# A decoder layer on one core: GpSimd takes the last pass of VectorE's exponentials, and six key tiles of a unit instead of five go that way

## The chip, the cores and the metric

The kernel runs on one core of a Trainium2 chip. Five engines work side by side: TensorE (PE: matmuls, and PEld, its weight loads), VectorE (DVE), ScalarE (ACT), GpSimd (POOL) and SyncE (SP, which here only issues DMAs). They order each other by semaphores. The metric is the device time of one execution in microseconds.

## The reference, cut to what matters

The layer is a gated linear attention block, a cross attention over 6404 context rows and a mixture of experts, each followed by a layer norm. The change concerns the softmax of the cross attention (16 heads of 8 dimensions, 1024 query rows):

```python
q = _split_heads(query @ Wq + bq)
k = _split_heads(key @ Wk + bk)
v = _split_heads(value @ Wv + bv)
logits = jnp.einsum('bhqd,bhkd->bhqk', q, k) / jnp.sqrt(jnp.float32(DH))
logits = logits + mask * -1000000000.0
attn = jax.nn.softmax(logits, axis=-1)
out = jnp.einsum('bhqk,bhkd->bhqd', attn, v)
```

There are 16 x 1024 x 6404 exponentials to be computed, and these, not the matmuls around them, are the large part of the elementwise work.

## The kernel before, in words

**Stages.** First the keys and values of the context are made (to about 62 us in the trace), then the gated linear attention for two blocks of 512 rows (to about 240 us). The cross attention runs from 244 to about 945 us, and the output projection and the experts follow.

**Units and tiles.** The cross attention is cut into `UNITS` = 8 units (two blocks of 512 queries times four groups of four heads). A unit goes over `KT` = 51 tiles of 128 keys. A key tile has two half steps, a = 0 and 1, each of two heads. PE writes the scores of a half step (`scores`, L1174, two matmuls) into one of three pairs of PSUM banks, in the order of the table `steps`. An engine turns these 128x1024 scores into exponentials in SBUF. Then PE multiplies the exponentials of the whole tile by the values (`sums`, L1186, four heads), in the order of the table `turns`. The scores of half step n may be written only when half step n-3 has been read by its engine (`consumed`).

**Who computes the exponentials.** In each unit, 46 tiles (`N_ACT`) go to ACT: one activation of 128x1024 per half step (L559), into a ring of four tiles, `prob`. Five tiles (`N_DVE`) go to DVE. It has no exponential, so `exp_step` builds it from bits and a polynomial in seven passes over 128x1024:

- L863: scale and clamp the scores from PSUM and write them as integers, `ebits` (in the area named `shared`);
- L866: take the mantissa, to `emant` (in the area named `state`);
- L867: keep only the exponent in `ebits`, in place;
- L870, L871, L872: three multiply-add passes of the polynomial, into `epoly`;
- L873: add the constant term and multiply by the power of two in `ebits`. Its end counts up `dve_exp`.

`epoly` holds exactly one tile: one half for a = 0 and one for a = 1. So L870 waits for `p_free`, the end of PE's sums over the tile that was in it before.

**Order.** DVE, ACT and PE each go through a program order that is fixed when the kernel is built. `DVE_STEPS` lists at which of the unit's 102 positions a half step is one of DVE's: from 12 on, every ninth. `DVE_SUMS` lists after which turn PE sums such a tile. PE runs up to `AHEAD` = 7 score positions ahead of the tile that it sums.

**The end of a unit.** `normalise` (L847, L849, L852) waits for the unit's last sums, copies them, has PE spread the denominators (L1206), and multiplies by the reciprocal. It stands in DVE's order between the last half step of a unit and the first of the next.

**POOL.** In the cross attention it has one instruction: it clears `wox` (L454) once the scores of seven units are written. SP waits for that before it loads the weights of the last stages. After it come four small `rsqrt` steps (L425).

## Time and profile before

| | us |
|---|---|
| median of 3 runs | 1031.09 (1030.63 to 1033.13) |
| profiled execution, its own time | 1032.72 |
| its span, from first to last instruction | 1030.6 |
| ACT busy | 775.5 (75%) |
| DVE busy | 820.4 (80%) |
| PE busy | 880.5 (85%) |
| POOL busy | 76.4 (7%) |

The profile's page gives busy times of engines over the whole span. A timeline lists instructions with their start and length; a view by stretches gives each engine's busy time in a window. Where a row says "idle before", the engine did nothing in that time, and the name behind the arrow is what released it. Each instruction carries the line of the kernel that wrote it.

### The profile page before, as it was taken

Reading aid. Unit: us, or ns where it says so; the run is one execution under the profiler, and the core shown is the slowest. Engines: PE = TensorE matmul, PEld = TensorE weight load, DVE = VectorE, ACT = ScalarE, POOL = GpSimd, SP = SyncE. Lnnn points to the kernel's source line nnn. Section 1 sums busy time; section 2 is a strip of 40 time slices with the busy share of each in tenths; the row PEclk is TensorE's granted clock in tenths of the full one; section 3 lists DMA queues with packets and bytes.
Section 4 is the critical chain, followed back from the end, with each engine's and each line's share of the span. In section 5 each row is a group of like instructions: output and inputs, shape, how many; then the busy total and the mean of one; then the engine's idle time right before and its main releaser. Section 6 shows DMA issues by size and latency. Waiting matters only on the chain.

```text
span 1030.6 us, 14503 instructions
## 1 busy us (share of the span) xinstructions
PE 880.5 (85%) x5769; PEld 252.6 (25%) x5769; DVE 820.4 (80%) x972; ACT 775.5 (75%) x910; POOL 76.4 (7%) x81
## 2 busy tenths in 40 slices
PE   5766556745999999999999999999999999998796
PEld 3424423530111111111111111111111111114453
DVE  5666447533998899799799989979979997998676
ACT  2336116215999999999999999999999999993211
POOL 3753113110000000000000000000000000000000
PEclk9987758666999999999999999999999999999799
DMA  7243011004300500410240040031024002000000
GB/s 272 99 113 94 0 32 21 1 0 88 98 1 13 81 6 1 69 31 2 34 66 1 10 87 3 1 62 37 1 32 67 1 1 79 2 1 1 1 1 21
DMA packets 20571, 39.44 MB, mean 38 GB/s; under 512 B 3158, under 2 KB 17624, under 8 KB 18824
## 3 DMA queue, kind: packets, MB, share of 16 engines
q1 hardware_dynamic: 20500, 38.48, 17.1%
q8 instruction: 47, 0.77, 0.3%
q14 instruction: 24, 0.20, 0.1%
HBM read 32.01 MB, written 6.46 MB: 37 GB/s over the span
## 4 chain that ended last, share of the span: by engine, by line
DVE 46%; PE 25%; ACT 15%; issue 8%; POOL 3%; DMA 3%; SPq 0%; POOLq 0%; DVEq 0%; ACTq 0%
ACT prob L559 13%; DVE shared L863 8%; PE ps L1186 8%; DVE epoly L871 5%; DVE epoly L873 5%; DVE epoly L872 5%; PE ps L1174 5%; DVE epoly L870 5%; DVE state L866 3%; DVE shared L867 3%; PE ps L1044 2%; DMA k_dram<-shared 2%; DVE shared L849 2%; DVE prob L725 1%; POOL rs L425 1%
## 5 line engine op out<-in xcount | busy, mean ns | idle before, releaser
L559 ACT ACTIVATE prob<-ps 128x1024 f32<-128x1024 f32 x736 | 686.2, 1043 | 13.3 <-PE ps L1174 12.0
L1186 PE MATMUL ps<-prob,vaug 128*9 128x512 f32 x2944 | 385.7, 596 | 0.0
L1174 PE MATMUL ps<-qaug,kbuf 64*128 64x512 bf16 x1632 | 286.0, 387 | 34.4 <-DVE shared L863 12.2
L1174 PEld LDWEIGHTS ps<-qaug,kbuf 64*128 64x128 bf16 x1632 | 67.1, 93 | 448.7 <-ACT prob L559 385.0
L863 DVE TENSOR_SCALAR shared<-ps 128x1024 int32<-128x1024 f32 x80 | 97.9, 1224 | 15.7 <-PE ps L1174 13.3
L873 DVE SCALAR_TENSOR_TENSOR epoly<-epoly,shared 128x1024 f32<-128x1024 f32 x80 | 98.0, 1225 | 2.8
L871 DVE SCALAR_TENSOR_TENSOR epoly<-epoly,state 128x1024 f32<-128x1024 f32 x80 | 98.0, 1225 | 2.7
L872 DVE SCALAR_TENSOR_TENSOR epoly<-epoly,state 128x1024 f32<-128x1024 f32 x80 | 98.0, 1225 | 2.7
L870 DVE SCALAR_TENSOR_TENSOR epoly<-state 128x1024 f32<-128x1024 f32 x80 | 97.5, 1219 | 0.0
L1186 PEld LDWEIGHTS ps<-prob,vaug 128*9 128x9 f32 x2944 | 43.8, 88 | 116.5 <-issue 96.8
L1044 PE MATMUL ps<-osb,kbuf 128*128 128x256 f32 x112 | 40.6, 532 | 24.3 <-ACT osb L516 21.6
L867 DVE TENSOR_SCALAR shared<-shared 128x1024 int32<-128x1024 int32 x80 | 55.6, 695 | 2.7
L866 DVE TENSOR_SCALAR state<-shared 128x1024 int32<-128x1024 int32 x80 | 55.5, 694 | 2.7
L454 POOL MEMSET kbuf<- 128x512 f32 x1 | 0.5, 525 | 623.1 <-PE ps L1174 623.1
L575 ACT ACTIVATE prob<-ps 128x512 f32<-128x512 f32 x18 | 10.8, 597 | 47.5 <-PE ps L1256 47.5
L1186 PE MATMUL ps<-epoly,vaug 128*9 128x512 f32 x320 | 41.8, 595 | 0.7 <-DVE epoly L873 0.7
L849 DVE RECIPROCAL shared<-ps 128x512 f32<-128x512 f32 x8 | 26.9, 3358 | 16.4 <-PE ps L1206 16.4
L725 DVE COPY_PREDICATED prob<-lmask,ps 128x1024 f32<-128x1024 uint16 x14 | 22.4, 1598 | 21.3 <-PE ps L1044 21.3
L475 ACT ACTIVATE kbuf<-ps,kbias 128x384 f32<-128x384 f32 x17 | 9.9, 581 | 37.4 <-POOL kbuf L414 17.0
L1044 PEld LDWEIGHTS ps<-osb,kbuf 128*128 128x128 f32 x112 | 28.9, 269 | 35.5 <-ACT osb L516 27.3
L516 ACT ACTIVATE osb<-kbuf 32x256 f32<-32x256 f32 x56 | 23.0, 411 | 17.5 <-DVE kbuf L714 17.0
L971 PE MATMUL ps<-kbuf,xw 128*128 128x384 f32 x34 | 18.3, 639 | 14.0 <-DMA kbuf<-in_ctxT 8.5
(193 smaller groups left out, 606.2 us busy)
## 6 DMA issues: line engine op xcount, KB each, us to landing
kbuf<-k_dram SPq DMA_DIRECT2D x96, 204.0 KB
k_dram<-shared SPq DMA_DIRECT2D x17, 288.0 KB, 2.3
qaug<-q_dram SPq DMA_DIRECT2D x24, 64.0 KB
kbuf<-in_c_krows SPq DMA_DIRECT2D x8, 165.8 KB
kbuf<-in_ctxT SPq DMA_DIRECT2D x1, 960.0 KB, 8.0
...
```

Of the source, the lines that this page charges most:

```text
L559: act.activation(prob[:, i % RING, 2 * a:2 * a + 2, :], ps[:, 2 * (n % 3):2 * (n % 3) + 2, :], ACT.Exp, scale=1.0 / LOG2).then_inc(s("act_ ...
L849: dve.reciprocal(rden[:, :], ps[:, 6 + u % 2, :]).then_inc(s("rden"), 1)
L863: dve.tensor_scalar(bits, ps[:, 2 * (n % 3):2 * (n % 3) + 2, :], EXP_BIAS, 0.0, ALU.add, ALU.max)\
L866: link(dve.tensor_scalar(mant.bitcast(I32), bits, MANTISSA, ONE_BITS, ALU.bitwise_and, ALU.bitwise_or))
L867: dve.tensor_scalar(bits, bits, EXPONENT, None, ALU.bitwise_and)
L870: link(dve.scalar_tensor_tensor(poly, mant, POLY[3] / POLY[4], mant, ALU.add, ALU.mult))
L871: link(dve.scalar_tensor_tensor(poly, poly, POLY[2] / POLY[4], mant, ALU.add, ALU.mult))
L872: link(dve.scalar_tensor_tensor(poly, poly, POLY[1] / POLY[4], mant, ALU.add, ALU.mult))
L873: dve.scalar_tensor_tensor(poly, poly, POLY[0] / POLY[4], bits.bitcast(F32), ALU.add, ALU.mult)\
L1044: ins = mm(ps[:, 2 * (lv % 2) + c // 2, 256 * (c % 2):256 * (c % 2) + 256], k_l[:, lv % 2, P * c:P * c + P], qx[:, lv % 2, :, P // 2 * c:P ...
L1174: ins = mm(ps[:, 2 * (n % 3) + i, :], kbuf[half(i), u % 2, a, t * P:t * P + P], qaug[half(i), 2 * u + a, :], start=True, stop=True)
L1186: ins = mm(ps[32 * h:32 * h + DH + 1, 6 + u % 2, :], vaug[:, t, u % NHG * HG + h, :], mine, start=first, stop=last, skip_group_check=True)
```

## The change

POOL takes over the last pass of each of DVE's half steps, as two instructions, since it has none that adds and multiplies at once: a `tensor_scalar` that adds the constant term to `epoly` in place, and a `tensor_tensor` that multiplies by the exponent bits. DVE now signals `dve_poly` after its sixth pass, POOL signals `far_exp` after the product, and PE waits for `far_exp` before it sums such a tile. `ebits` gets a second buffer, in the area of `xT`. And `N_DVE` goes from 5 to 6: ACT has 45 tiles per unit, DVE and POOL 6, and the two tables are spaced anew.

```diff
-N_DVE = 5
+N_DVE = 6
 N_ACT = KT - N_DVE
-DVE_STEPS = tuple(12 + 9 * j for j in range(2 * N_DVE))
-DVE_SUMS = tuple((DVE_STEPS[2 * j + 1] + 5) // 2 for j in range(N_DVE))
+DVE_STEPS = tuple(12 + 15 * j // 2 for j in range(2 * N_DVE))
+DVE_SUMS = tuple((DVE_STEPS[2 * j + 1] + 7) // 2 for j in range(N_DVE))
...
-        ebits = carve(2, TB).bitcast(I32)
+        ebits0 = carve(2, TB).bitcast(I32)
...
+        ebits = [ebits0, xT[:, :].rearrange("p (h t) -> p h t", h=2).bitcast(I32)]
...
-            pool.wait_ge(s("scores"), (UNITS - 1) * NS)
-            pool.memset(wox[:, :, :], 0.0).then_inc(s("wox_zero"), 1)
+            for i in range(UNITS * 2 * N_DVE):
+                if i == (UNITS - 1) * 2 * N_DVE:
+                    pool.wait_ge(s("scores"), (UNITS - 1) * NS)
+                    pool.memset(wox[:, :, :], 0.0).then_inc(s("wox_zero"), 1)
+                poly = epoly[:, 2 * (i % 2):2 * (i % 2) + 2, :]
+                pool.wait_ge(s("dve_poly"), i + 1)
+                link(pool.tensor_scalar(poly, poly, POLY[0] / POLY[4], None, ALU.add))
+                pool.tensor_tensor(poly, poly, ebits[i % 2].bitcast(F32), ALU.mult).then_inc(s("far_exp"), 1)
...
-                bits, mant, poly = ebits[:, :, :], emant, epoly[:, 2 * a:2 * a + 2, :]
+                bits, mant, poly = ebits[i % 2], emant, epoly[:, 2 * a:2 * a + 2, :]
                 if i:
-                    dve.wait_ge(s("dve_exp"), i)
+                    dve.wait_ge(s("dve_poly"), i)
+                if i >= 2:
+                    dve.wait_ge(s("far_exp"), i - 1)
...
-                link(dve.scalar_tensor_tensor(poly, poly, POLY[1] / POLY[4], mant, ALU.add, ALU.mult))
-                dve.scalar_tensor_tensor(poly, poly, POLY[0] / POLY[4], bits.bitcast(F32), ALU.add, ALU.mult)\
-                    .then_inc(s("dve_exp"), 1)
+                dve.scalar_tensor_tensor(poly, poly, POLY[1] / POLY[4], mant, ALU.add, ALU.mult)\
+                    .then_inc(s("dve_poly"), 1)
...
-                    pe.wait_ge(s("dve_exp"), 2 * (u * N_DVE + t - N_ACT) + 2)
+                    pe.wait_ge(s("far_exp"), 2 * (u * N_DVE + t - N_ACT) + 2)
```

VectorE's row before, the first tile's second half step and the start of the next tile. `shared` holds the bits, `state` the mantissa, `epoly` the polynomial; the word in brackets is the semaphore waited for:

```order
L863 TENSOR_SCALAR shared<-ps 128x1024 [waits scores,dve_exp]
L866 TENSOR_SCALAR state<-shared 128x1024 [waits dve_bits]
L867 TENSOR_SCALAR shared<-shared 128x1024 [waits dve_order]
L870 SCALAR_TENSOR_TENSOR epoly<-state 128x1024
L871 SCALAR_TENSOR_TENSOR epoly<-epoly,state 128x1024 [waits dve_order]
L872 SCALAR_TENSOR_TENSOR epoly<-epoly,state 128x1024 [waits dve_order]
L873 SCALAR_TENSOR_TENSOR epoly<-epoly,shared 128x1024 [waits dve_order]
L863 TENSOR_SCALAR shared<-ps 128x1024 [waits scores,dve_exp]
L866 TENSOR_SCALAR state<-shared 128x1024 [waits dve_bits]
L867 TENSOR_SCALAR shared<-shared 128x1024 [waits dve_order]
L870 SCALAR_TENSOR_TENSOR epoly<-state 128x1024 [waits p_free]
```

VectorE's row after, the same place (its lines are numbered nine higher there):

```order
L872 TENSOR_SCALAR xT<-ps 128x1024 [waits scores,dve_poly]
L875 TENSOR_SCALAR state<-xT 128x1024 [waits dve_bits]
L876 TENSOR_SCALAR xT<-xT 128x1024 [waits dve_order]
L879 SCALAR_TENSOR_TENSOR epoly<-state 128x1024
L880 SCALAR_TENSOR_TENSOR epoly<-epoly,state 128x1024 [waits dve_order]
L881 SCALAR_TENSOR_TENSOR epoly<-epoly,state 128x1024 [waits dve_order]
L872 TENSOR_SCALAR shared<-ps 128x1024 [waits scores,far_exp,dve_poly]
L875 TENSOR_SCALAR state<-shared 128x1024 [waits dve_bits]
L876 TENSOR_SCALAR shared<-shared 128x1024 [waits dve_order]
L879 SCALAR_TENSOR_TENSOR epoly<-state 128x1024 [waits p_free]
```

The seventh pass has left VectorE, and the first pass of the next half step follows the sixth directly. The wait for `p_free` stands in the same place, now one pass closer to the end of the polynomial before it.

GpSimd's row before, from its last instruction in the block stage to its end:

```order
L425 TENSOR_TENSOR rs<-rs,minus_half 128x16 [waits rs_in]
L425 TENSOR_TENSOR rs<-rs,minus_half 128x4 [waits rs_in]
L454 MEMSET kbuf 128x512 [waits scores]
L425 TENSOR_TENSOR rs<-rs,minus_half 128x4 [waits rs_in] x4
```

GpSimd's row after, from the same place, to the third of its 96 pairs:

```order
L426 TENSOR_TENSOR rs<-rs,minus_half 128x16 [waits rs_in]
L426 TENSOR_TENSOR rs<-rs,minus_half 128x4 [waits rs_in]
L460 TENSOR_SCALAR epoly<-epoly 128x1024 [waits dve_poly]
L461 TENSOR_TENSOR epoly<-epoly,shared 128x1024 [waits pool_order]
L460 TENSOR_SCALAR epoly<-epoly 128x1024 [waits dve_poly]
L461 TENSOR_TENSOR epoly<-epoly,xT 128x1024 [waits pool_order]
L460 TENSOR_SCALAR epoly<-epoly 128x1024 [waits dve_poly]
L461 TENSOR_TENSOR epoly<-epoly,shared 128x1024 [waits pool_order]
```

GpSimd, which had nothing between these steps and the clearing of `wox`, now has a pair for every half step of VectorE.

TensorE's row before, around the last two turns of the first unit (`epoly` is a tile of DVE's, `prob` one of ACT's):

```order
L1186 MATMUL ps<-epoly,vaug 9x512 [waits dve_exp]
L1186 MATMUL ps<-epoly,vaug 9x512 x3
L1174 MATMUL ps<-qaug,kbuf 128x512 [waits act_exp]
L1174 MATMUL ps<-qaug,kbuf 128x512
L1174 MATMUL ps<-qaug,kbuf 128x512 [waits act_exp]
L1174 MATMUL ps<-qaug,kbuf 128x512
L1186 MATMUL ps<-prob,vaug 9x512 [waits act_exp]
L1186 MATMUL ps<-prob,vaug 9x512 x3
```

TensorE's row after, the same two turns:

```order
L1194 MATMUL ps<-prob,vaug 9x512 [waits act_exp]
L1194 MATMUL ps<-prob,vaug 9x512 x3
L1182 MATMUL ps<-qaug,kbuf 128x512 [waits act_exp]
L1182 MATMUL ps<-qaug,kbuf 128x512
L1182 MATMUL ps<-qaug,kbuf 128x512 [waits act_exp]
L1182 MATMUL ps<-qaug,kbuf 128x512
L1194 MATMUL ps<-epoly,vaug 9x512 [waits far_exp]
L1194 MATMUL ps<-epoly,vaug 9x512 x3
```

The polynomial tile was the last but one to be summed; now it is the last of the unit, and what follows the unit's sums follows it.

## Rows read from the trace of the kernel before

**Rows 1.** Busy us by stretch, one unit; columns: PE, PEld, DVE, ACT, POOL, PEclk, DMA, GB/s.
```profile
429.20:515.70 86.50, 82.92 (x616) 14.71 (x614) 78.85 (x74) 85.73 (x93) 0.00 (x0) 1.00 0.18 29
```

**Rows 2.** The page's costliest groups: shape xcount | busy us, mean ns | idle before.
```profile
L559 ACT ACTIVATE prob<-ps 128x1024 f32<-128x1024 f32 x736 | 686.2, 1043 | 13.3 <-PE ps L1174 12.0
...
L873 DVE SCALAR_TENSOR_TENSOR epoly<-epoly,shared 128x1024 f32<-128x1024 f32 x80 | 98.0, 1225 | 2.8
```

**Rows 3.** Timeline of VectorE, last half steps of a unit; columns: start us, length us, instruction.
```profile
403.02 1.23 DVE L863 TENSOR_SCALAR shared<-ps 128x1024 int32<-128x1024 f32 x1
404.28 0.69 DVE L866 TENSOR_SCALAR state<-shared 128x1024 int32<-128x1024 int32 x1
...
405.62 1.22 DVE L870 SCALAR_TENSOR_TENSOR epoly<-state 128x1024 f32<-128x1024 f32 x1
...
410.64 1.22 DVE L863 TENSOR_SCALAR shared<-ps 128x1024 int32<-128x1024 f32 x1
...
417.01 1.22 DVE L873 SCALAR_TENSOR_TENSOR epoly<-epoly,shared 128x1024 f32<-128x1024 f32 x1
421.67 0.69 DVE L847 COPY osb<-ps 128x512 f32<-128x512 f32 x1 [3.43 <-PE ps L1186]
...
428.52 1.22 DVE L863 TENSOR_SCALAR shared<-ps 128x1024 int32<-128x1024 f32 x1
```

**Rows 4.** Timeline, TensorE: last sums of that unit; end of the eighth unit.
```profile
420.55 1.05 PE L1186 MATMUL ps<-prob,vaug 128*9 128x512 f32 x8
...
936.11 1.22 DVE L873 SCALAR_TENSOR_TENSOR epoly<-epoly,shared 128x1024 f32<-128x1024 f32 x1
...
937.39 1.05 PE L1186 MATMUL ps<-epoly,vaug 128*9 128x512 f32 x8 [0.67 <-DVE epoly L873]
...
939.36 0.69 DVE L847 COPY osb<-ps 128x512 f32<-128x512 f32 x1 [2.03 <-PE ps L1186]
```

**Rows 5.** POOL's groups by line and shape, the large ones.
```profile
L448 POOL TENSOR_TENSOR prob<-prob,gnw 128x1024 f32<-128x1024 f32 x2 | 4.8, 2376 | 0.2
L434 POOL MEMSET osb<- 128x2048 f32 x2 | 3.6, 1804 | 0.1
```

**Rows 6.** Timeline of POOL and VectorE around POOL's product, block stage.
```profile
95.96 2.35 POOL L448 TENSOR_TENSOR prob<-prob,gnw 128x1024 f32<-128x1024 f32 x1
96.68 1.91 DVE L712 TENSOR_TENSOR kbuf<-kbuf 128x256 f32<-128x256 f32 x1 [0.22 <-DVE prob L725]
```

**Rows 7.** Timeline, POOL and VectorE, first level of the block stage.
```profile
72.21 0.43 DVE L712 TENSOR_TENSOR kbuf<-kbuf 128x256 f32<-128x256 f32 x1 [0.84 <-ACT kbuf L506]
72.25 1.07 POOL L440 TENSOR_TENSOR kbuf<-kbuf 128x256 f32<-128x256 f32 x1 [7.49 <-ACT kbuf L506]
72.55 1.06 DVE L714 TENSOR_TENSOR kbuf<-kbuf 128x256 f32<-128x256 f32 x1
```

**Rows 8.** Timeline, POOL and VectorE, key stage.
```profile
26.31 0.96 POOL L414 TENSOR_TENSOR kbuf<-kbuf,shared 128x384 f32<-128x384 f32 x1 [3.20 <-DVE shared L637]
26.41 0.55 DVE L644 TENSOR_TENSOR vaug<-ps,bv 128x384 f32<-128x384 f32 x1
...
27.23 1.49 POOL L418 TENSOR_TENSOR shared<-kbuf,shared 128x384 bf16<-128x384 f32 x1
27.35 0.34 DVE L637 CAST shared<-kbuf 128x384 bf16<-128x384 f32 x1
...
27.61 0.34 DVE L640 CAST shared<-kbuf 128x384 bf16<-128x384 f32 x1
...
60.76 0.91 POOL L418 TENSOR_TENSOR shared<-kbuf,shared 128x384 bf16<-128x384 f32 x1
60.88 1.00 DVE L640 CAST shared<-kbuf 128x384 bf16<-128x384 f32 x1
```

**Rows 9.** Start of the cross attention: busy us by stretch (columns of rows 1), timeline.
```profile
240.00:250.00 10.00, 4.56 (x18) 0.87 (x22) 2.12 (x4) 5.10 (x6) 0.00 (x0) 0.50 0.40 92
```
```profile
249.27 1.89 PE L1186 MATMUL ps<-prob,vaug 128*9 128x512 f32 x8
```

## The prediction

> **What bounds the kernel now.** I looked first at one unit by stretches [rows 1], because the cross attention is 8 units and 8 x 86.5 = 692 of the 1030.6 us. In the 86.5 us of a unit, ACT is busy 85.7 and works without a break. PE's 82.9 and DVE's 78.9 are nearly as high. ACT's share is 92 half steps; 686.2 us over 736 of them are 0.932 us each [rows 2], so 85.8 per unit. DVE only looks looser. In its timeline one half step follows the other every 7.62 us (403.02 to 410.64), and ten of them are 76.2 [rows 3]. The unit's end takes the rest: from 418.24, the end of the last polynomial (417.01 + 1.22), to the next unit's first pass at 428.52 are 10.3 us. 76.2 + 10.3 = 86.5, the unit again. Only 3.43 us of this is a wait, for PE's last sums [rows 3]. So two chains of the same length bound the kernel: ACT's, and DVE's half steps with the unit's end behind them. A change gains only if it shortens both.
>
> **What the change takes away.** ACT does 90 half steps per unit instead of 92: 2 x 0.932 = 1.9 us, 15 us in eight units, if nothing else ends later. DVE loses its last pass, 1.225 us [rows 2] with its gap 1.26, so a half step costs 7.62 - 1.26 = 6.36. There are 12: 76.3 us against 76.2. DVE's chain is no shorter, even if POOL disturbed nothing. Everything else that the change adds lies on that chain.
>
> **What POOL's two passes take.** The product has a row of its own size: 128x1024 in f32, two inputs, 2.38 us in the mean and 2.35 beside a waiting VectorE [rows 5, 6]. I use 2.35. POOL's `tensor_scalar` is in no row. From below it is bounded by the memset, 2048 elements in 1.80 us [rows 5], so 0.90 for 1024; from above by the product, 2.35. I take 1.2: like the memset it has at most one stream in each direction. For the signals I add 0.08 us from VectorE to POOL and 0.07 between POOL's two passes, a little more than the 0.05 that PE needs behind VectorE (937.34 to 937.39) [rows 4].
>
> **What POOL does to VectorE.** This is the largest term. While POOL's product runs from 95.96 to 98.31, a VectorE instruction with two SBUF inputs, which takes 0.43 where it is not held (the first of rows 7), takes 1.91 us and ends at 98.59, 0.28 behind POOL's [rows 6, 7]. The same happens to a cast, which like L866 and L867 reads one SBUF tensor: 1.00 instead of 0.34 [rows 8], ending 0.21 behind POOL. An instruction that reads PSUM and one SBUF tensor is not held: 0.55 beside POOL's 0.96 [rows 8]. So two of these cannot run together, and the later one stands until the first is done. Of the six passes that stay on DVE, only L863 (PSUM to SBUF) is free. The others, L866 and L867 (fast: 0.69 against 1.22) and L870 to L872 (two SBUF inputs), are of the held kinds.
>
> The Trainium skill (SBUF — State Buffer, Who interferes with whom) states this as a lock on a shared port pair, held for the whole instruction, against VectorE instructions with two SBUF inputs or in a two-port mode; the trace agrees, with 1.91 against 0.43.
>
> Place the pair in DVE's time, with 0 at the end of L872: L863 runs from 0.03 to 1.25, L866 from 1.28 to 1.97, L867 from 2.01, L870 from 2.62 (the offsets 1.26 and 2.60 behind L863 of rows 3). POOL's `tensor_scalar` runs from 0.08 to 1.28, hidden under L863. The product is ready at 1.35, when L866 has the way; it goes in at 1.97 and holds L867 until 4.32. That a waiting POOL instruction gets in between two of VectorE's is what rows 7 show: POOL's L440 started at 72.25 and took 1.07, of which 0.68 lie behind L712's end at 72.64, and L714, queued right behind L712, took 1.06 in place of some 0.4: it waited for POOL. So each pair costs DVE 2.35 us, in eleven of twelve half steps; the twelfth pair falls in the wait at the unit's end.
>
> **The wait for `epoly`.** A tile's second half is done when POOL's product is, at 4.32. PE starts 0.05 later and sums for 1.05 [rows 4], and 0.06 later `p_free` lets L870 of the next tile start: 5.48. It would have been ready at 4.32 + 0.61 = 4.93. So 0.55 to 0.6 us are lost per tile, five times in a unit. Before, this wait never showed (L870's idle time is zero), since only DVE's own work lay behind it.
>
> **The unit's end.** The last tile summed is now a polynomial tile. From the end of L872: 0.08 + 1.2 + 0.07 + 2.35 + 0.05 + 1.05 = 4.8 to the end of the sums. From there to the next unit's L863 it took 421.60 to 428.52 = 6.92 [rows 3, 4]. In all 11.7, against 10.3.
>
> **The sum.** A unit: 12 x 6.36 = 76.3, 11 x 2.35 = 25.9, 5 x 0.6 = 3.0, and 11.7, together 116.9 us instead of 86.5, so 30.4 more. Seven of these are 213. In the eighth, the chain grows by 76.3 + 25.9 + 3.0 - 76.2 = 29.0. The copy started 2.02 behind the last polynomial (937.34 to 939.36) and will start 0.08 + 1.2 + 0.07 + 2.35 + 0.05 + 1.05 + 0.07 = 4.87 behind it: 31.9 in all. Together 245 us. The profiled execution took 1032.7, 1.6 above the median of 1031.1, so the median goes to **1276 us**. ACT's 15 us are then no part of it: ACT has 84 us of work in 117.
>
> **What costs nothing.** The clearing of `wox` now stands behind 84 pairs, at the start of the last unit; a whole unit lies between it and the first use of the weights loaded behind it. If that cover were gone, its price would be one load of the weights. The wait for `far_exp` in front of L863 looks at the half step before last, done 4.3 us after that one's L872, while a half step takes 8.7.
>
> **Bounds of the unknown pass.** If the `tensor_scalar` takes 0.9 to 1.1, the product starts ahead of L866, at 1.15 at 1.0 us of it. L866 starts at 3.50 instead of 1.28, 2.2 per half step, and the wait for `epoly` (3.50 + 1.16 = 4.66 against 4.84) is gone. The unit is 76.3 + 24.2 + 11.5 = 112.0, and the time 1031 + 7 x 25.5 + 27 = 1237. If it takes 2.35, L866 is held from 1.28 to 2.43 and the product comes on top: 3.5 per half step. The unit is 76.3 + 38.5 + 3.0 + 12.9 = 130.7, and the time 1031 + 7 x 44.2 + 46 = 1386.
>
> The Trainium skill (GPSIMD Engine Reference, Performance versus the Vector engine) has bodies with few operations run at 1.03 cycles per element at 1.2 GHz. An estimate from that page for 1024 elements is 0.88 us, and by it the sum would be 1237 instead of 1276. Only the memset's row stands beside it here, and agrees.
>
> **Rivals.**
> - *VectorE keeps the way.* In rows 8 two casts in a row went by before POOL's L418 did (1.49 instead of 0.91). If POOL gets in only when DVE waits, then the pair of an even half step runs at the end of the next one, and that of an odd one in front of `p_free`. With 0 at the end of an odd half step: the late product to 2.35, L866 and L867 to 3.77, then the `tensor_scalar` and the product of the odd one to 7.39, the sums to 8.54, L870 to L872 to 12.3, and 6.36 for the odd half step: 18.6 per tile against 18.0 above. A unit is 12.7 + 5 x 18.6 + 14.1 = 119.8, the time about 1300. The order matters little, since what can't overlap adds up to the same.
> - *The two engines don't hold each other here.* Then a half step takes 6.36, but the pair still stands in front of PE. The product ends at 3.7, `p_free` comes at 4.86, and L870 was ready at 2.62: 2.2 per tile. The unit is 76.3 + 11.2 + 11.7 = 99.2, and the time 1031 + 7 x 12.7 + 14.1 = 1134. Rows 6 to 8 speak against it; for it only that no row has a `scalar_tensor_tensor` of DVE beside POOL.
> - *Not slower: the pair hides under L863 to L867.* This needs no holding and a pair that is done and summed before L870 at 2.62, so a pair of at most 2.62 - 1.16 - 0.15 = 1.3 us. Then DVE's unit is 76.3 + 9.5 = 85.8, 0.7 under today's, and the time 1025. The product alone takes 2.35, so that the point is missed by more than a us.
> - *TensorE's clock falls.* It was granted 1.00 (2.4 GHz) in the whole of rows 1, with PE busy 82.9 of 86.5. With 117 us it would be idle a third of the time. In a stretch where it was busy 4.6 of 10 us the granted clock was 0.50 (1.2 GHz), and the sums took 1.89 instead of 1.05 [rows 9]. If that held all through, PE's 82.9 us would become at most 82.9 x 1.8 = 149 per unit, and the time 1031 + 8 x 62.5 = 1531. Since the engine is then never idle, this can't last; in part of the time it adds 0.84 per wait for `epoly`, some 35 us.
>
> **How the numbers follow.** That POOL and VectorE hold each other and the time lies between 1237 and about 1330, with the order above or VectorE's first: 0.74; the time is 1276. The same with a slow `tensor_scalar` or some clock lost, 1330 to 1390: 0.13. No holding, 1134: 0.07. Clock low for long: 0.03. Not slower: 0.02, and 0.01 of this faster. The range goes from 1230 to 1395, which holds 0.87 by these cases, and no less since its ends are the bounds of the unknown pass. A difference under 0.3% can't be told from none in this kernel. Faster by more than that: 0.01; within it: 0.01; slower: 0.98.
>
> **What would show it.** In the profile after: half steps of VectorE 8.7 us apart, with one of L876 or L875 (the old L867, L866) stretched from 0.69 to about 3; POOL's product at 2.4 without waiting, or longer if it is the one held; ACT busy 84 us of a unit of 117, waiting for scores; the idle time in front of L879 at 0.6 for every second half step. The prediction is wrong if VectorE's passes keep their lengths beside POOL's, or if POOL's `tensor_scalar` lies outside 0.9 to 2.4 us.

## The result and the profile after

| | before | after |
|---|---|---|
| median | 1032.11 us (4 runs, 1030.63 to 1037.51) | 1408.41 us (4 runs, 1406.92 to 1409.46) |
| profiled execution, its span | 1030.6 | 1405.9 |
| DVE busy | 820.4 | 992.5 |
| ACT busy | 775.5 | 779.9 |
| PE busy | 880.5 | 964.4 |
| POOL busy | 76.4 | 597.5 |

The ratio is 1.363 (95% interval 1.358 to 1.369): 376 us slower, where the forecast was 245 slower and the range ended at 1395. One unit, from copy to copy of its sums, now takes 133.3 us. The view by stretches shows it (the columns of [rows 1]):

```profile
512.58:645.89 133.31, 93.42 (x616) 13.96 (x614) 100.31 (x75) 86.33 (x90) 65.22 (x24) 0.85 0.12 19
```

No engine is full. ACT has 86.3 us of work (85.7 before, 84 forecast), but in 133 instead of 86.5. TensorE's granted clock is 0.85 instead of 1.00. The groups by line, which answer to [rows 2], say what the engines wait for:

```profile
L566 ACT ACTIVATE prob<-ps 128x1024 f32<-128x1024 f32 x720 | 690.6, 1031 | 373.8 <-PE ps L1182 372.7
L1182 PE MATMUL ps<-qaug,kbuf 64*128 64x512 bf16 x1632 | 301.7, 427 | 180.2 <-DVE shared L872 113.4 <-DVE xT L872 55.2 <-issue 5.3
L460 POOL TENSOR_SCALAR epoly<-epoly 128x1024 f32<-128x1024 f32 x96 | 267.6, 2787 | 554.1 <-DVE epoly L881 554.1
L879 DVE SCALAR_TENSOR_TENSOR epoly<-state 128x1024 f32<-128x1024 f32 x96 | 221.3, 2305 | 166.8 <-PE ps L1194 166.8
...
L1194 PE MATMUL ps<-epoly,vaug 128*9 128x512 f32 x384 | 89.3, 1022 | 144.7 <-POOL epoly L461 144.7
...
L876 DVE TENSOR_SCALAR xT<-xT 128x1024 int32<-128x1024 int32 x48 | 67.4, 1403 | 1.6
```

Read backwards, they give the chain. ACT waits 373.8 us for scores. PE can't write these, since in its order they stand behind scores whose banks DVE has not read (L872). DVE is late because its first polynomial pass waits 166.8 us for PE's sums (L1194), and these wait for POOL's product. Beside these waits stand stretched passes: L879 takes 2305 ns in the mean instead of 1219 (the old L870), and L876 takes 1403 on `xT` instead of 695 (the old L867). And POOL's new `tensor_scalar` takes **2787 ns**, longer than the product with its two inputs.

The timeline (start, length, instruction, idle before) of one tile shows where each of these happens:

```profile
607.48 1.23 DVE L881 SCALAR_TENSOR_TENSOR epoly<-epoly,state 128x1024 f32<-128x1024 f32 x1
...
608.79 2.79 POOL L460 TENSOR_SCALAR epoly<-epoly 128x1024 f32<-128x1024 f32 x1 [5.85 <-DVE epoly L881]
...
610.00 0.69 DVE L875 TENSOR_SCALAR state<-xT 128x1024 int32<-128x1024 int32 x1
...
610.73 1.41 DVE L876 TENSOR_SCALAR xT<-xT 128x1024 int32<-128x1024 int32 x1
...
611.67 2.69 POOL L461 TENSOR_TENSOR epoly<-epoly,shared 128x1024 f32<-128x1024 f32 x1
...
612.05 3.39 DVE L879 SCALAR_TENSOR_TENSOR epoly<-state 128x1024 f32<-128x1024 f32 x1
...
616.74 1.23 DVE L881 SCALAR_TENSOR_TENSOR epoly<-epoly,state 128x1024 f32<-128x1024 f32 x1
...
618.05 2.79 POOL L460 TENSOR_SCALAR epoly<-epoly 128x1024 f32<-128x1024 f32 x1 [3.69 <-DVE epoly L881]
...
620.92 2.66 POOL L461 TENSOR_TENSOR epoly<-epoly,xT 128x1024 f32<-128x1024 f32 x1
...
623.64 1.90 PE L1194 MATMUL ps<-epoly,vaug 128*9 128x512 f32 x8 [1.42 <-POOL epoly L461]
...
625.60 1.23 DVE L879 SCALAR_TENSOR_TENSOR epoly<-state 128x1024 f32<-128x1024 f32 x1 [4.21 <-PE ps L1194]
```

Two kinds of steps alternate, counted here from one L881 to the next. In the one, from 607.48 to 616.74 (an a = 1 half step), DVE is held twice: L876 by the `tensor_scalar` (1.41 for 0.69) and L879 by the product (3.39 for 1.23). L872 and L875 are free (0.69 at 610.00). It takes 9.26 us. In the other (an a = 0 half step) DVE is held once, L876 again, and then it waits 4.21 us, because the next tile's L879 needs the sums of the tile before (623.64, they last 1.90 at this clock). It takes 11.38 (616.74 to 628.12). The unit's end is the last part:

```profile
637.37 1.23 DVE L881 SCALAR_TENSOR_TENSOR epoly<-epoly,state 128x1024 f32<-128x1024 f32 x1
...
641.53 2.34 POOL L461 TENSOR_TENSOR epoly<-epoly,xT 128x1024 f32<-128x1024 f32 x1
...
643.93 1.90 PE L1194 MATMUL ps<-epoly,vaug 128*9 128x512 f32 x8 [5.87 <-POOL epoly L461]
...
645.89 0.69 DVE L854 COPY osb<-ps 128x512 f32<-128x512 f32 x1 [7.30 <-PE ps L1194]
...
653.08 1.22 DVE L872 TENSOR_SCALAR shared<-ps 128x1024 int32<-128x1024 f32 x1
```

From the end of L881 (638.60) to the next unit's first pass it is 14.5 us. Nobody holds the product here, and it takes 2.34.

### The profile page after: what moved, and what is told of

It reads as the page before. It is cut to its first block, busy times and chain, and to the rows that moved or that the text cites. A ratio compares the mean times of both kernels' runs of the same rounds, so it can differ in the third digit from the quotient of the medians.

```text
span 1405.9 us, 14703 instructions
## 1 busy us (share of the span) xinstructions
PE 964.4 (69%) x5769; PEld 247.9 (18%) x5769; DVE 992.5 (71%) x988; ACT 779.9 (55%) x894; POOL 597.5 (42%) x273
## 4 chain that ended last, share of the span: by engine, by line
DVE 54%; POOL 20%; PE 17%; issue 4%; DMA 2%; ACT 2%; SPq 0%; POOLq 0%; DVEq 0%; ACTq 0%
DVE epoly L879 15%; POOL epoly L460 10%; POOL epoly L461 9%; DVE epoly L880 8%; DVE epoly L881 8%; PE ps L1194 7%; DVE xT L876 5%; DVE xT L872 4%; DVE state L875 3%; DVE shared L856 2%; PE ps L1052 2%; DMA k_dram<-shared 1%; DVE prob L732 1%; PE ps L1182 1%; POOL rs L426 1%
## 5 line engine op out<-in xcount | busy, mean ns | idle before, releaser
L566 ACT ACTIVATE prob<-ps 128x1024 f32<-128x1024 f32 x720 | 690.6, 1031 | 373.8 <-PE ps L1182 372.7
L460 POOL TENSOR_SCALAR epoly<-epoly 128x1024 f32<-128x1024 f32 x96 | 267.6, 2787 | 554.1 <-DVE epoly L881 554.1
L1182 PE MATMUL ps<-qaug,kbuf 64*128 64x512 bf16 x1632 | 301.7, 427 | 180.2 <-DVE shared L872 113.4
L1194 PE MATMUL ps<-prob,vaug 128*9 128x512 f32 x2880 | 398.8, 627 | 0.8 <-ACT prob L566 0.8
L879 DVE SCALAR_TENSOR_TENSOR epoly<-state 128x1024 f32<-128x1024 f32 x96 | 221.3, 2305 | 166.8 <-PE ps L1194 166.8
L1194 PE MATMUL ps<-epoly,vaug 128*9 128x512 f32 x384 | 89.3, 1022 | 144.7 <-POOL epoly L461 144.7
L461 POOL TENSOR_TENSOR epoly<-epoly,shared 128x1024 f32<-128x1024 f32 x48 | 129.0, 2688 | 4.0
L461 POOL TENSOR_TENSOR epoly<-epoly,xT 128x1024 f32<-128x1024 f32 x48 | 125.0, 2604 | 4.0
L880 DVE SCALAR_TENSOR_TENSOR epoly<-epoly,state 128x1024 f32<-128x1024 f32 x96 | 117.6, 1225 | 3.3
L881 DVE SCALAR_TENSOR_TENSOR epoly<-epoly,state 128x1024 f32<-128x1024 f32 x96 | 117.6, 1225 | 3.3
L872 DVE TENSOR_SCALAR shared<-ps 128x1024 int32<-128x1024 f32 x48 | 58.7, 1223 | 14.7 <-PE ps L1182 13.3
L1194 PEld LDWEIGHTS ps<-prob,vaug 128*9 128x9 f32 x2880 | 43.1, 89 | 144.8 <-issue 127.5
L876 DVE TENSOR_SCALAR xT<-xT 128x1024 int32<-128x1024 int32 x48 | 67.4, 1403 | 1.6
L876 DVE TENSOR_SCALAR shared<-shared 128x1024 int32<-128x1024 int32 x48 | 61.6, 1283 | 1.6
L872 DVE TENSOR_SCALAR xT<-ps 128x1024 int32<-128x1024 f32 x48 | 58.8, 1224 | 1.7
L1194 PEld LDWEIGHTS ps<-epoly,vaug 128*9 128x9 f32 x384 | 6.1, 94 | 177.3 <-POOL epoly L461 177.3
```

The lines of the kernel that those rows point to most:

```text
L460: link(pool.tensor_scalar(poly, poly, POLY[0] / POLY[4], None, ALU.add))
L461: pool.tensor_tensor(poly, poly, ebits[i % 2].bitcast(F32), ALU.mult).then_inc(s("far_exp"), 1)
L566: act.activation(prob[:, i % RING, 2 * a:2 * a + 2, :], ps[:, 2 * (n % 3):2 * (n % 3) + 2, :], ACT.Exp, scale=1.0 / LOG2).then_inc(s("act_ ...
L872: dve.tensor_scalar(bits, ps[:, 2 * (n % 3):2 * (n % 3) + 2, :], EXP_BIAS, 0.0, ALU.add, ALU.max)\
L876: dve.tensor_scalar(bits, bits, EXPONENT, None, ALU.bitwise_and)
L879: link(dve.scalar_tensor_tensor(poly, mant, POLY[3] / POLY[4], mant, ALU.add, ALU.mult))
```

## The experiments

All ratios are to the kernel before, run on the same chip, with 95% intervals. The first two part the change in two.

**six_no_pool**: six tiles and the new tables, all seven passes on DVE (from the kernel before).

```diff
-N_DVE = 5
+N_DVE = 6
-DVE_STEPS = tuple(12 + 9 * j for j in range(2 * N_DVE))
-DVE_SUMS = tuple((DVE_STEPS[2 * j + 1] + 5) // 2 for j in range(N_DVE))
+DVE_STEPS = tuple(12 + 15 * j // 2 for j in range(2 * N_DVE))
+DVE_SUMS = tuple((DVE_STEPS[2 * j + 1] + 7) // 2 for j in range(N_DVE))
```

> The kernel before with the new number of tiles and the new tables alone: six tiles per unit on VectorE, which does all seven passes itself; POOL does nothing. Theory (the pair on POOL costs the time): a half step stays 7.62 us, 12 are 91.4, and the unit's end behind the last polynomial is about 8, as the last tile summed is VectorE's. A unit is 99.5 to 100.5 us against 86.5, the time about 1140. Rival (the sixth tile and the spacing of the tables cost most of it): well above 1250.

Measured: 1200.85 us, 1.161 (1.156 to 1.167), some 60 above the 1140 of the first theory and below the rival's 1250. Twelve half steps of 7.62 and the unit's end of 10.3 would be 101.7 us per unit; it takes 107.3 in the mean. The group of L870 tells what lies between:

```profile
L870 DVE SCALAR_TENSOR_TENSOR epoly<-state 128x1024 f32<-128x1024 f32 x96 | 117.3, 1222 | 43.3 <-PE ps L1186 43.3
```

That is 43.3 us of waiting for sums, 5.4 per unit, which was nothing before. So even without POOL, PE comes late to a polynomial tile. The cause is settled further down.

**pool_five**: POOL's pair, but five tiles and the old tables (from the kernel after).

```diff
-N_DVE = 6
+N_DVE = 5
-DVE_STEPS = tuple(12 + 15 * j // 2 for j in range(2 * N_DVE))
-DVE_SUMS = tuple((DVE_STEPS[2 * j + 1] + 7) // 2 for j in range(N_DVE))
+DVE_STEPS = tuple(12 + 9 * j for j in range(2 * N_DVE))
+DVE_SUMS = tuple((DVE_STEPS[2 * j + 1] + 5) // 2 for j in range(N_DVE))
```

> The pair on POOL alone, with five tiles per unit and the old tables. Theory: first half step 6.4, then 20.6 us per tile as measured in the changed kernel, 9.3 for the last half step and about 16 for the unit's end: 6.4 + 4 x 20.6 + 9.3 + 16 = 114 us, the time about 1250. Rival (the sixth tile is what does not fit): within 3% of the kernel before.

Measured: 1298.66 us, 1.256 (1.250 to 1.262), a unit of 119.4, some 49 above the 1250 expected. With the old tables the pair costs 266 us, and the sixth tile with its tables adds 110. These are no fixed shares of the loss: without POOL the sixth tile and its tables cost 168 (six_no_pool). Nor are the 266 all length and holding:

```profile
L872 DVE TENSOR_SCALAR xT<-ps 128x1024 int32<-128x1024 f32 x40 | 49.0, 1225 | 92.1 <-PE ps L1182 92.1
```

In front of the second half step of a tile DVE waits 92.1 us for scores, where the kernel after has 1.7. With the old tables PE comes to the sums early and waits 4.3 to 5.6 us for POOL's product in front of them (in the trace's window from 380 to 660 us). The scores behind these sums come late by it; this is read from the order, no run takes it apart.

The next five ask what the pair does: does it hold DVE, or does it delay PE?

**pair_beside**: the pair runs on a spare tile and nobody waits for it. The constant term and the power of two are left out of the result. From the kernel after:

```diff
-                poly = epoly[:, 2 * (i % 2):2 * (i % 2) + 2, :]
+                poly = xtok[:, :, :].rearrange("p a b -> p (a b)").rearrange("p (h t) -> p h t", h=2)
+                other = state[:, HG:2 * HG, :].rearrange("p a b -> p (a b)").rearrange("p (h t) -> p h t", h=2)
-                pool.tensor_tensor(poly, poly, ebits[i % 2].bitcast(F32), ALU.mult).then_inc(s("far_exp"), 1)
+                link(pool.tensor_tensor(poly, poly, other, ALU.mult))
-                if i >= 2:
-                    dve.wait_ge(s("far_exp"), i - 1)
...
-                    pe.wait_ge(s("far_exp"), 2 * (u * N_DVE + t - N_ACT) + 2)
+                    pe.wait_ge(s("dve_poly"), 2 * (u * N_DVE + t - N_ACT) + 2)
```

> POOL's two passes run at the same moments but on a tile of their own, and nobody waits for them: PE sums the polynomial as VectorE leaves it, so the constant term and the power of two are left out of these tiles. What is left of the change's cost is the holding. Theory: half steps of 9.3 us with one of the integer passes and the fourth pass stretched, unit 6.4 + 11 x 9.3 + 8 = 116, the time about 1270. Rival (no holding, only latency): half steps of 6.36, the unit bound by ScalarE at 85 us, the time 1015 to 1030.

Measured: 1276.35 us, 1.234 (1.223 to 1.246). The timeline:

```profile
549.14 2.77 POOL L461 TENSOR_SCALAR xtok<-xtok 128x1024 f32<-128x1024 f32 x1 [3.77 <-DVE epoly L880]
...
551.00 1.46 DVE L875 TENSOR_SCALAR xT<-xT 128x1024 int32<-128x1024 int32 x1
...
552.00 2.67 POOL L462 TENSOR_TENSOR xtok<-xtok,state 128x1024 f32<-128x1024 f32 x1
...
552.38 3.37 DVE L878 SCALAR_TENSOR_TENSOR epoly<-state 128x1024 f32<-128x1024 f32 x1
```

The theory had 1270. The stretched passes are those of the kernel after, though POOL touches none of DVE's data and nothing in the program makes DVE wait for POOL. The two engines hold each other; the rival without holding has fallen.

**six_passes**: the same without POOL at all, a pair that costs nothing (same parts left out). To six_no_pool it adds:

```diff
-                link(dve.scalar_tensor_tensor(poly, poly, POLY[1] / POLY[4], mant, ALU.add, ALU.mult))
-                dve.scalar_tensor_tensor(poly, poly, POLY[0] / POLY[4], bits.bitcast(F32), ALU.add, ALU.mult)\
+                dve.scalar_tensor_tensor(poly, poly, POLY[1] / POLY[4], mant, ALU.add, ALU.mult)\
                     .then_inc(s("dve_exp"), 1)
```

> Six tiles per unit and the changed tables, no POOL, and VectorE's last pass is left out (so the constant term and the power of two are missing from these tiles). It is the change with a pair on POOL that costs nothing. Expected by the sum of passes: 12 x 6.36 = 76.3, the unit's end about 8, and up to 0.5 per tile in front of the fourth pass: a unit of 85 to 88 us and 1020 to 1045 us. If the sixth tile costs by itself, as the run with seven passes (1201 us) may mean, it is above 1060.

Measured: 1081.97 us, 1.050 (1.045 to 1.055), above the 1020 to 1045 that the sum of passes gave. So with the new tables a free pair would already lose 51 us, with 42.8 us of waiting at L870. Against it, the holding alone costs 1276 - 1082 = 194 us.

**delay_small2**: the pair is replaced by five powers of 128x4, which last about as long (5.67 to 5.90 us; the pair 5.53) but move almost no data. Constant and power of two are left out again. From the kernel after:

```diff
-                link(pool.tensor_scalar(poly, poly, POLY[0] / POLY[4], None, ALU.add))
-                pool.tensor_tensor(poly, poly, ebits[i % 2].bitcast(F32), ALU.mult).then_inc(s("far_exp"), 1)
+                for k in range(5):
+                    link(pool.tensor_tensor(small[:, 0, 0:4], small[:, 1, 0:4],
+                                            minus_half[:, :].broadcast_to([P, 4]), ALU.pow))
+                pool.sem_inc(s("far_exp"), 1)
```

> The changed kernel, but in place of the pair POOL does five powers of 128x4, one behind the other, and PE waits for them: the latency of the pair (about 5.5 us against 5.6) without its data. The constant term and the power of two are left out of the polynomial tiles. Theory (VectorE is held only by POOL passes over large data): all VectorE passes keep their lengths, only the fourth pass of every other half step waits, 4.0 to 4.9 us; a tile takes about 17.6, a unit 12.7 + 5 x 17.6 + 14.4 = 115, the time about 1260. Rival (VectorE is held as long as POOL executes): passes of VectorE stretched by up to 1 us each and a time near 1400.

Measured: 1260.46 us, 1.223 (1.214 to 1.232), the 1260 of the theory.

```profile
612.10 5.67 POOL L461 TENSOR_TENSOR xtok<-xtok,minus_half 128x4 f32<-128x4 f32 x5 [0.47 <-DVE epoly L883]
...
619.32 1.23 DVE L881 SCALAR_TENSOR_TENSOR epoly<-state 128x1024 f32<-128x1024 f32 x1 [4.59 <-PE ps L1196]
```

DVE's passes keep their lengths beside it, and only the wait for `epoly` and the longer unit's end are left. The delay alone costs 1260 - 1082 = 178 us. This includes the lower clock behind PE's waits: some of the sums took 1.89 us here. Holding and delay together would be 372; the kernel after is 326 above 1082. The two overlap by 46 us, as a DVE that waits for sums isn't held in that time.

**two_epoly**: the kernel after with a second `epoly`, used by every other tile, so that L879 waits for the sums of the tile before last.

```diff
...
-                if i >= 2:
-                    dve.wait_ge(s("p_free"), p_turn((i - 2) // (2 * N_DVE), N_ACT + (i - 2) % (2 * N_DVE) // 2))
+                if i >= 4:
+                    dve.wait_ge(s("p_free"), p_turn((i - 4) // (2 * N_DVE), N_ACT + (i - 4) % (2 * N_DVE) // 2))
...
```

> The changed kernel with a second tile for the polynomial, so that VectorE's fourth pass waits for the sums of the tile before last. Theory (VectorE is held by POOL in each half step, 0.72 by the tensor_scalar and 2.2 by the product): both half steps take 9.3 us, the 4.2 us waits in front of L879 vanish, but the holds that these waits covered come in their place: 2.1 us less in five half steps of a unit, the time about 1320. Rival (the latency of POOL and PE through the single tile is the main cost): a gain of 4.2 x 5 per unit, the time about 1240 or lower.

Measured: 1337.84 us, 1.294 (1.287 to 1.300), near the 1320 of the theory and far from the rival's 1240.

```profile
597.38 3.36 DVE L886 SCALAR_TENSOR_TENSOR state<-state 128x1024 f32<-128x1024 f32 x1
```

The wait of 4.21 is gone, but in its place every half step is now held by the product (the next one 3.38 at 606.60), and one follows the other after 9.22 us: a tile is 18.4 instead of 20.6. So a buffer wins back 71 us, and what stays is the holding.

**product_only**: DVE adds the constant itself, as a one-input pass, and POOL only multiplies (from the kernel after).

```diff
-                link(pool.tensor_scalar(poly, poly, POLY[0] / POLY[4], None, ALU.add))
...
+                dve.tensor_scalar(poly, poly, POLY[0] / POLY[4], None, ALU.add)\
...
```

> VectorE adds the constant term itself (a tensor_scalar in its fast form, about 0.65 us), POOL does the product alone. Theory: the product starts at 0.08 under L863's successor (PSUM to SBUF) and ends at 2.43; the mantissa pass is held 1.15 us, and the fourth pass finds its tile free. A half step is 7.0 + 1.15 = 8.15, a unit 7.0 + 11 x 8.15 + 11 = 107.7, the time about 1200. Rival (POOL's tensor_scalar holds nothing and costs nothing, all is the product): within 2% of the changed kernel's 1408.

Measured: 1224.13 us, 1.186 (1.182 to 1.189).

```profile
609.13 2.35 POOL L460 TENSOR_TENSOR epoly<-epoly,shared 128x1024 f32<-128x1024 f32 x1 [6.38 <-DVE epoly L881]
...
610.35 1.68 DVE L874 TENSOR_SCALAR state<-xT 128x1024 int32<-128x1024 int32 x1
```
```profile
L881 DVE TENSOR_SCALAR epoly<-epoly 128x1024 f32<-128x1024 f32 x96 | 66.6, 694 | 3.3
```

The pass that took POOL 2.79 us takes DVE 0.69 (L881), and the product is partly hidden under L871, the pass out of PSUM, so DVE is held 1.0 us only. This is 184 us faster than the kernel after and still 192 slower than before.

The next three are about the pass that I had no row for.

**sizes**: the kernel before, with one more POOL instruction behind each half step, on spare tiles, in turns of size and kind.

```diff
...
+            for i in range((UNITS - 1) * 2 * N_DVE):
+                pool.wait_ge(s("dve_exp"), i + 1)
+                k = i % 8
+                n = (1024, 512, 256, 1024, 1024, 512, 1024, 16)[k]
+                if k in (0, 1, 2, 7):
+                    link(pool.tensor_scalar(t0[:, 0:n], t0[:, 0:n], 1.0, None, ALU.add))
+                elif k == 3:
+                    link(pool.tensor_scalar(t1[:, 0:n], t0[:, 0:n], 1.0, None, ALU.add))
+                elif k in (4, 5):
+                    link(pool.tensor_tensor(t0[:, 0:n], t0[:, 0:n], t1[:, 0:n], ALU.mult))
+                else:
+                    link(pool.memset(t0[:, 0:n], 1.0))
```

> The kernel before; POOL, idle there, does one extra pass on spare tiles at the end of each half step of VectorE in seven units: tensor_scalar of 128x1024, 128x512, 128x256 and 128x16 in place and 128x1024 out of place, tensor_tensor of 128x1024 and 128x512, memset of 128x1024. Nobody waits for them. If tensor_scalar's 2.79 us are a cost per element, 512 take 1.4 and 256 take 0.7; if they are a fixed part of 1.9 and a pass at one element per cycle, 2.3 and 2.1. VectorE: with tensor_scalar 1024 the mantissa pass is free and the exponent pass held 0.7 us; with the product of 1024 the mantissa pass is held 1.15; with 512 and less hardly anything. The time 1040 to 1060.

Measured: 1054.42 us, 1.021 (1.018 to 1.024). POOL's groups by line and shape:

```profile
L460 POOL TENSOR_SCALAR xtok<-xtok 128x1024 f32<-128x1024 f32 x9 | 25.1, 2794 | 106.1 <-DVE epoly L887 106.1
L462 POOL TENSOR_SCALAR state<-xtok 128x1024 f32<-128x1024 f32 x9 | 24.9, 2770 | 60.7 <-DVE epoly L887 60.7
L464 POOL TENSOR_TENSOR xtok<-xtok,state 128x1024 f32<-128x1024 f32 x9 | 21.3, 2366 | 69.4 <-DVE epoly L887 69.4
...
L460 POOL TENSOR_SCALAR xtok<-xtok 128x512 f32<-128x512 f32 x9 | 13.4, 1490 | 50.5 <-DVE epoly L887 50.5
...
L460 POOL TENSOR_SCALAR xtok<-xtok 128x256 f32<-128x256 f32 x9 | 7.6, 850 | 76.0 <-DVE epoly L887 76.0
L466 POOL MEMSET xtok<- 128x1024 f32 x8 | 7.6, 952 | 59.8 <-DVE epoly L887 59.8
```

From 256 to 512 elements it is 0.64 us more, from 512 to 1024 1.30 more: 2.5 ns per element, so it is no fixed cost. It is the same in place and out of place (2.79 and 2.77). The one-input `tensor_scalar` is slower than the two-input product.

**half_constant**: the kernel after, with the constant added by a 128x512 `tensor_scalar`, to one head of each two; for the other head it is left out.

```diff
-                link(pool.tensor_scalar(poly, poly, POLY[0] / POLY[4], None, ALU.add))
+                link(pool.tensor_scalar(poly[:, 0, :], poly[:, 0, :], POLY[0] / POLY[4], None, ALU.add))
```

> The changed kernel with POOL's tensor_scalar over one of the two heads of a half step only (128x512, 1.49 us in the run on sizes, against 2.79), so the constant term is missing from the other head. Theory (POOL's tensor_scalar is on the chain from the polynomial to PE): an even half step loses 2.79 - 1.49 = 1.3 us less what the mantissa pass is held in its place (0.3), an odd one 0.3, the unit's end 1.3: some 1.0 x 5 + 0.3 x 6 + 1.3 = 8 us per unit, the time 1335 to 1350. If the tensor_scalar is hidden under VectorE's passes, as the prediction took it: within 15 us of 1408.

Measured: 1300.11 us, 1.260 (1.254 to 1.266): 108 us less than the kernel after, more than either theory had. Of the runs with both passes on POOL it is also the nearest to what my prediction assumed (1.49 us instead of 1.2), and its timeline is close to the one that I had drawn:

```profile
630.09 1.49 POOL L460 TENSOR_SCALAR epoly<-epoly 128x512 f32<-128x512 f32 x1 [4.29 <-DVE epoly L881]
...
631.66 2.67 POOL L461 TENSOR_TENSOR epoly<-epoly,xT 128x1024 f32<-128x1024 f32 x1
...
632.16 2.72 DVE L876 TENSOR_SCALAR shared<-shared 128x1024 int32<-128x1024 int32 x1
...
634.38 1.05 PE L1194 MATMUL ps<-epoly,vaug 128*9 128x512 f32 x8 [1.16 <-POOL epoly L461]
...
635.50 1.23 DVE L879 SCALAR_TENSOR_TENSOR epoly<-state 128x1024 f32<-128x1024 f32 x1 [0.61 <-PE ps L1194]
```

The product starts inside L875 (0.83 long), takes 2.67 for it instead of 2.34, and holds L876. Its end, 4.3 us behind the polynomial's, is where the prediction had it, and the wait for `epoly` is 0.61. The half steps are 8.55 (621.54 to 630.09) and 9.24 (630.09 to 639.33), predicted 8.71 and 9.31. A unit is 119.6, predicted 116.9. What is left is about the size of TensorE's clock: from 501.96 to 621.54 four of six sums over polynomial tiles took 1.90, 1.89, 1.58 and 1.76 instead of 1.05, together 2.9 us.

**offsets**: as sizes, but a full `tensor_scalar` or product, started 0 to 6 small instructions later. It asks at which time each of them holds a pass.

```diff
...
+                for k in range(2 * (i % 8 // 2)):
+                    link(pool.tensor_scalar(t0[:, 0:16], t0[:, 0:16], 1.0, None, ALU.add))
+                if i % 2:
+                    link(pool.tensor_scalar(t0[:, :], t0[:, :], 1.0, None, ALU.add))
+                else:
+                    link(pool.tensor_tensor(t0[:, :], t0[:, :], t1[:, :], ALU.mult))
```

> The kernel before, with one POOL pass of 128x1024 on spare tiles per half step of VectorE, tensor_tensor and tensor_scalar in turn, started 0.1, 0.8, 1.4 and 2.1 us behind the start of L863's successor by small passes of 128x16. Nobody waits for it. If tensor_tensor holds the way all through its run and tensor_scalar only in its last third, as the run on sizes suggests: beside tensor_tensor the first pass of VectorE that starts after it is held to its end at each offset; beside tensor_scalar, passes that start in its first 1.2 to 1.8 us keep their lengths and the one that starts later is held to its end. If tensor_scalar holds all through, the first pass behind it is held as well.

Measured: 1106.93 us, 1.074 (1.068 to 1.080). One `tensor_scalar` that starts ahead of L876, and one that starts during it:

```profile
367.98 3.20 POOL L460 TENSOR_SCALAR xtok<-xtok 128x1024 f32<-128x1024 f32 x1
...
368.44 1.12 DVE L876 TENSOR_SCALAR state<-shared 128x1024 int32<-128x1024 int32 x1
...
386.38 3.11 POOL L460 TENSOR_SCALAR xtok<-xtok 128x1024 f32<-128x1024 f32 x1
...
386.90 1.41 DVE L877 TENSOR_SCALAR shared<-shared 128x1024 int32<-128x1024 int32 x1
...
388.22 1.21 DVE L880 SCALAR_TENSOR_TENSOR epoly<-state 128x1024 f32<-128x1024 f32 x1
```

My expectation fell: the `tensor_scalar` doesn't hold only towards its end. In both cases a pass that starts 0.5 us behind it is held by 0.4 to 0.7 us; the passes behind that one are free. At the last offset a pass with two inputs that starts 1.0 behind it is held by 0.7. The products held the first pass out of SBUF behind them at each offset, to about 0.15 us before their own end. So the `tensor_scalar` lets DVE through in its middle, and the product doesn't. Towards its end the kind of pass seems to matter: passes with two SBUF inputs that started 0.6 to 1.3 us before its end were free, as L880 here; the fast passes with one input that started 0.9 us or less before it, as L876 of the kernel after, were held to its end. But the free ones all stood beside a `tensor_scalar` that was itself longer than usual (3.1 to 3.6 us), so the two are not fully separated, and which part of its work does the holding stays open.

The next one is about the clock.

**keep_warm**: the kernel after, with matmuls that are used for nothing put ahead of PE's waits from the second unit on, 10 before the sums and 6 before late scores.

```diff
+            def warm(u, n):
+                if u:
+                    pe.wait_ge(s("rden"), u)
+                    for k in range(n):
+                        mm(ps[:, 6 + (u + 1) % 2, :], qaug[:, 0, 0:P], qaug[:, 0, :], start=True, stop=True)
...
+                    if at >= 40:
+                        warm(u, 6)
                     pe.wait_ge(s("dve_bits"), u * 2 * N_DVE + same)
...
+                    warm(u, 10)
                     pe.wait_ge(s("far_exp"), 2 * (u * N_DVE + t - N_ACT) + 2)
```

> The changed kernel, and PE does idle matmuls (bf16, into a bank that holds nothing at that time) in front of its waits for POOL and for VectorE: 10 and 6 of 128x512. Nothing of the computation changes. If the clock is part of the cost: PEclk at 1.00, the sums of a polynomial tile 1.05 instead of 1.90 us, and 0.85 us less per tile, six times in a unit: 35 to 41 us less than 1408, so about 1370. If not: within 10 us of 1408.

Measured: 1396.54 us, 1.355 (1.348 to 1.363), only 12 us below the kernel after, where 35 to 41 were expected.

```profile
618.94 1.05 PE L1204 MATMUL ps<-epoly,vaug 128*9 128x512 f32 x8 [0.20 <-POOL epoly L461]
...
620.06 1.23 DVE L879 SCALAR_TENSOR_TENSOR epoly<-state 128x1024 f32<-128x1024 f32 x1 [3.37 <-PE ps L1204]
```

Within the unit it did what it should: the sums take 1.05 again, DVE's wait is 3.37 instead of 4.21, and a tile is 19.80 (600.26 to 620.06) instead of 20.64. But the added matmuls make the first tile's sums late (L879 waits 5.85 at 673.63), and the unit's end stays at the low clock (sums 1.90 at 638.39) with 1.2 us more of waiting for the denominators. Its share in a tile is 0.84 us; the 12 us are what was left after these costs. That the whole 35 to 41 us could be had back is not shown.

The last two ask what bounded the kernel before, and whether there was anything to win.

**spread**: the kernel before with DVE's first half steps of a unit spread out and `normalise` cut in two between them, so that DVE's chain gets slack (from the kernel before).

```diff
-DVE_STEPS = tuple(12 + 9 * j for j in range(2 * N_DVE))
+DVE_STEPS = (5, 14, 24, 39, 48, 57, 66, 75, 84, 93)
...
-                if u:
-                    normalise(u - 1)
+                    if u and j == 1:
+                        copy_sums(u - 1)
+                    if u and j == 2:
+                        divide_sums(u - 1)
...
-                if at == 0 and u:
+                if at == 12 and u:
...
```

> The kernel before, with VectorE's chain loosened in place of new work for POOL: the ten half steps are spread over the whole unit (positions 5 to 93), and a unit's sums are copied behind the second half step of the next unit and divided behind its third, so that VectorE no longer waits 3.4 us for the last sums and 2.2 us for the denominators. Its chain is then 76.2 + 4.8 = 81 us against ScalarE's 92 x 0.932 = 85.8, and ScalarE alone bounds the unit. Theory (both chains bound at 86.5 before): 0.5 to 0.7 us less per unit, 1031 to about 1026. Rival (ScalarE's chain alone was the bound): no difference that can be measured.

Measured: 1032.46 against 1032.86 us, 1.000 (0.998 to 1.002). Two units by stretches:

```profile
429.00:602.00 173.00, 166.72 (x1238) 29.66 (x1230) 157.77 (x148) 171.52 (x185) 0.00 (x0) 1.00 0.19 30
```

ACT is busy 171.5 of 173.0 us, and DVE, with slack now, waits for scores instead. A unit takes 86.28 us instead of 86.52, so slack in DVE's chain gives 0.24 at most, 2 us in all, and the total doesn't show it. ACT's chain is the one that sets the length.

**six_passes_early**: six_passes, with PE's sums of a polynomial tile one turn earlier.

```diff
-DVE_SUMS = tuple((DVE_STEPS[2 * j + 1] + 7) // 2 for j in range(N_DVE))
+DVE_SUMS = tuple((DVE_STEPS[2 * j + 1] + 5) // 2 for j in range(N_DVE))
```

> Six tiles, six passes, no POOL (constant term and power of two left out of these tiles), and PE sums such a tile half a turn to one turn earlier: the spacing of the kernel before (+5) in place of the changed one (+7). Theory (VectorE's fourth pass waits 1.1 us per tile because PE's order puts the sums behind scores that wait for VectorE itself): these waits go from 35.6 us to under 10, the last tile is summed one turn before the unit's end, and the time is 1035 to 1050 instead of 1082. Rival (the sixth tile's 76.3 us and the unit's end are the bound): within 8 us of 1082.

Measured: 1035.69 us, 1.004 (1.002 to 1.007).

```profile
420.60:507.40 86.80, 82.12 (x618) 14.49 (x614) 79.29 (x75) 84.30 (x91) 0.00 (x0) 1.00 0.18 30
```

The waiting at L870 is down from 42.8 us to 0.8, and 46 us are back. So it was the new table that made PE late in six_no_pool and six_passes. It holds scores that wait for DVE ahead of the sums that DVE waits for. But even now, with a pair that costs nothing, a unit takes 87.0 us (copies at 507.85 and 594.85), as against 86.5. ACT has slack, and DVE's chain, twelve half steps of 6.36 and the unit's end, is as long as ACT's was. So with either table the change could not have gained, however cheap POOL had been. Six tiles with a free pair and the loosened unit's end of spread were not run. By an estimate DVE's chain would then be 76.3 + 4.8 = 81 us and ACT's 90 x 0.932 = 84, some 2 us under today's unit. No version that was run beats the kernel before.

## Why the prediction was right or wrong

**Right: the side, and the three kinds of cost.** The half step without L873 is 6.36 us wherever nothing is held (519.86 to 526.22 after, 605.68 to 612.05 in delay_small2). The unheld product takes 2.34 to 2.37. The pass out of PSUM (L872) keeps its 1.22 everywhere. "DVE's chain is no shorter" is what six_passes_early shows. The waiting product does get in between two DVE passes. PE's wait for the pair, DVE's wait for `epoly` and the longer end of the unit are all there. Not as forecast was which pass is held: L879 stands 3.39 us, where L876 or L875 should have stood about 3.

**Wrong: the term "I take 1.2" for POOL's `tensor_scalar`, and its bound of 2.35.** It takes 2.79, which is the sign of being wrong that the prediction had named (outside 0.9 to 2.4 us). I argued from streams: one in, one out, so no slower than the product. Neither the size runs nor the kernel after bear that out. The case of a slow pass was wrong in its mechanism too. It took the `tensor_scalar` to hold DVE like the product, 3.5 us per pair; measured are 0.7 by the `tensor_scalar`, whose middle lets L875 through, and 2.2 by the product where it holds at all.

The Trainium skill (GPSIMD Engine Reference, Performance versus the Vector engine) has 1.03 cycles per element for bodies of few operations, by which 0.88 us was the estimate; the trace has more than three times that, and the sum of 1237 by that page was further off than mine.

What this did to each line of the sum, for one unit:

| | predicted | measured | times | us |
|---|---|---|---|---|
| first half step, nothing held | 6.36 | 6.36 | 1 | 0 |
| half step a = 1, held by the pair | 8.71 | 9.26 | 6 | 3.3 |
| half step a = 0, with the wait for `epoly` | 9.31 | 11.38 | 5 | 10.4 |
| end of the unit | 11.7 | 14.5 | 1 | 2.8 |

That is 16.5 us per unit, 132 in eight, and 1276 + 132 = 1408. That this meets the time to the us is partly luck. At the copy of the eighth unit's sums the kernel after is 372 us behind (1311.65 against 939.36), where the forecast had 245; that is 127, and 3 more are lost in the stages behind it.

Of the 16.5, 5.1 are PE's sums: I took 1.05, they take 1.90 on the critical path, six times a unit in all but the first. Some 0.3 are a longer wait for the denominators. The other 11 follow from the `tensor_scalar`. The wait for `epoly` came out at 4.2, not 0.6, and not only by the 1.6 us that the pass is longer. In that half step most of the product runs when L879 is already due, and there it no longer holds DVE: 4.2 of waiting and 0.7 of holding stand in the place of 0.6 of waiting and 2.35 of holding. half_constant bears this out: with 1.49 us for the pass, the schedule is nearly the one predicted, and the time is 1300, of which about 8 x 2.9 = 23 are the clock (an estimate from one unit).

**Too light: "TensorE's clock falls ... in part of the time it adds ... some 35 us".** It did, for 46 x 0.85 = 39 us by the trace's lengths; keep_warm confirms the 0.84 in a tile. I had it as a rival with a chance, beside the slow pass. But both come from the same wait. With the pass at 1.49 us, a sum behind 1.16 us of idling took 1.05, one behind 2.45 took 1.90; in the kernel after two sums behind 0.96 and 1.18 took 1.04, and the 46 behind 1.25 to 7.05 took 1.90. Without these 39 us the time would be an estimated 1369, off the point but inside the range; the slow pass alone doesn't take it out. The range should have added it to 1386 at its upper end, which gives 1421 and would have held 1408, though partly because that case had the holding too high.

**Half right: "two chains of the same length bound the kernel".** The lengths were right, but spread shows that loosening DVE's gains at most 0.24 us per unit, so ACT's is the one that bounds before the change. The other binds only after it. It changes nothing in the sum, since DVE's was the one that grew.

**Left out: the new table.** The prediction took the sums to come as soon as the tile is ready. By the +7 in `DVE_SUMS` they come later; that costs 46 us when POOL is not there, and nothing that shows when it is: there PE waits 0.96 to 7.05 us for POOL's product in front of these sums.

**The rivals.** No holding (1134) fell to pair_beside. Not slower (1025) fell with it, and six_passes_early puts its best case at 1036. "VectorE keeps the way" (1300) is not what happens: the product starts 0.09 us behind the `tensor_scalar`, inside L876, and L879 is the one that waits. The chances given to the cases add up to 0.99, a slip that decides nothing. That POOL needs two instructions for the pass was taken as given; no run tries it with one.
